# A two-layer transformer kernel: k's stacked rows issued by GpSimd, and other orders in the first step, between the layers and at the end

**Trace summary.** How to read it: one execution, slowest core, us unless ns; L and a number is a source line. 1 busy time by engine, 2 the same in 40 slices (tenths; PEclk the granted TensorE clock), 3 DMA queues, 4 the chain that set the end, 5 groups by cost and what they waited for, 6 DMA issues and landing times.

```text
span 712.9 us, 14729 instructions
## 1 busy us (share of the span) xinstructions
PE 643.9 (90%) x5630; PEld 567.6 (80%) x5630; DVE 439.1 (62%) x854; ACT 405.2 (57%) x703; POOL 339.4 (48%) x371
## 2 busy tenths in 40 slices
PE   7798779999999998787999987999999999999976
PEld 6675668999998987676887866878787978878866
DVE  4643654757565755666767766677686868564330
ACT  2225366656566656445475765757576675757522
POOL 4305628525252526247082675826547281824433
PEclk8977779999999999899899998999999999999999
DMA  7557965454545466203232543321304132320100
GB/s 212 126 101 177 182 146 123 84 135 85 135 81 139 88 153 134 59 2 100 75 89 73 165 99 111 88 81 44 110 19 118 52 96 56 85 68 10 42 26 17
DMA packets 105643, 67.50 MB, mean 95 GB/s; under 512 B 43575, under 2 KB 101465, under 8 KB 105574
## 3 DMA queue, kind: packets, MB, share of 16 engines
q1 hardware_dynamic: 95182, 53.91, 31.5%
q0 software_dynamic: 5184, 8.00, 4.8%
q10 hardware_dynamic: 5208, 4.65, 2.4%
HBM read 30.27 MB, written 7.11 MB: 52 GB/s over the span
## 4 chain that ended last, share of the span: by engine, by line
PE 37%; DVE 17%; SPq 14%; POOL 11%; DMA 8%; issue 7%; ACT 5%; ACTq 1%; POOLq 0%; DVEq 0%
PE ps L1392 10%; SPq L360 10%; PE ps L1598 8%; PE ps L1618 5%; POOL g_lo L536 3%; DVE mx L1118 3%; PE ps L1508 2%; PE ps L1435 2%; DVE z L1050 2%; SPq L344 2%; POOL qk_row L544 2%; DMA stack<-qk_h 2%; POOL stack L499 2%; DVE rs L1104 2%; DMA gate_a<-gates_scratch 2%
## 5 line engine op out<-in xcount | busy, mean ns | idle before, releaser
L536 POOL TENSOR_TENSOR g_lo<-g_y,g_hi 128x768 fp32r<-128x768 f32 x48 | 88.0, 1842 | 183.7 <-ACT g_hi L793 183.7
L1598 PE MATMUL ps<-hs,w 128*128 128x256 f32 (+1 forms) x1008 | 136.9, 291 | 6.4 <-ACT g_y L788 3.3
L1598 PEld LDWEIGHTS ps<-hs,w 128*128 128x128 f32 (+1 forms) x1008 | 127.2, 193 | 12.7 <-ACT g_y L788 6.1
L769 ACT ACTIVATE prob<-ps 128x1024 f32<-128x1024 f32 x96 | 95.0, 1024 | 39.1 <-PE ps L1542 19.6
L788 ACT ACTIVATE g_y<-ps 128x256 f32<-128x256 f32 x144 | 54.8, 383 | 71.0 <-PE ps L1598 65.9
L1618 PE MATMUL ps<-w,g_hi 128*128 128x288 f32 x576 | 91.8, 302 | 0.0
L1392 PE MATMUL ps<-wqkv,hs 128*128 128x288 f32 (+1 forms) x448 | 76.8, 325 | 8.4 <-ACT qk_row L736 7.1
L1118 DVE TENSOR_REDUCE mx<-ps 128x4 f32<-128x1024 f32 x64 | 75.1, 1220 | 13.7 <-PE ps L1508 13.7
L1618 PEld LDWEIGHTS ps<-w,g_hi 128*128 128x128 f32 x576 | 79.9, 188 | 2.6
L1392 PEld LDWEIGHTS ps<-wqkv,hs 128*128 128x128 f32 (+1 forms) x448 | 68.0, 209 | 12.7 <-ACT qk_row L736 7.5
L521 POOL TENSOR_TENSOR hs<-y,hs 128x512 fp32r<-128x512 f32 x32 | 47.8, 1493 | 37.5 <-DVE hs L1060 37.5
(11 more groups left out here) (144 smaller groups left out, 1193.5 us busy)
## 6 DMA issues: line engine op xcount, KB each, us to landing
stack<-qk_h SPq DMA_DIRECT2D x84, 126.0 KB
stack<-qk_l SPq DMA_DIRECT2D x42, 126.0 KB
stack<-qk_h POOLq DMA_DIRECT2D x40, 126.0 KB, 3.9
w_raw<-in_w SPq DMA_DIRECT2D x6, 432.0 KB, 6.1
stack<-qk_l POOLq DMA_DIRECT2D x20, 126.0 KB, 4.7
xp<-in_x SPq DMA_DIRECT2D x16, 144.0 KB, 4.6
v_scratch<-qk_row SPq DMA_DIRECT2D x16, 144.0 KB, 3.3
v_sb<-v_scratch SPq DMA_DIRECT2D x8, 288.0 KB, 5.7
```

The costliest lines, as they stand in the source:

```text
L536: pool.tensor_tensor(g_lo[:, 3 * j:3 * j + 3, :], g_y[:, (u + j) % 2, :, :], g_hi[:, 3 * j:3 * j + 3, :].bitcast(F32), ALU.subtract).then_ ...
L769: act.activation(prob[:, at:at + 2, :], ps[:, bank:bank + 2, :], ACT.Exp).then_inc(exp_done, 1)
L1598: ins = pe.matmul(ps[:, (W0, W1)[m % 2], 0:TOK], w1[0:rows, b, m * P:(m + 1) * P], hs[0:rows, 1, a, :], start=(n == 0), stop=(n == len(PAS ...
```

**Timings so far.**

- time, median of 3 runs: 719.05 us (718.5 to 722.53)
- profiled execution: 714.73 us, its span 712.9 us
- TensorE matmul busy: 643.9 us, 90%
- VectorE, ScalarE, GpSimd busy: 439.1, 405.2, 339.4 us
- granted TensorE clock, mean: 0.943
- stack issues by SyncE: 84 + 42
- stack issues by GpSimd: 40 + 20

**Computes.**

```python
# layer 0
ada = silu(c) @ ada_w + ada_b        # six parts: shift, scale, gate, twice
x = x + gate_msa * attention(modulate(layernorm(x), shift_msa, scale_msa))
x = x + gate_mlp * mlp(modulate(layernorm(x), shift_mlp, scale_mlp))   # exact gelu
# layer 1: rmsnorm in place of layernorm, rmsnorm of q and k per head,
# tanh of the gates, tanh form of gelu, the heads over a sequence's own tokens
# in layer 0 attention is among the 16 heads of one token group:
attn = einsum('nthd,ntkd->nthk', q * scale, k)      # layer 0
attn = einsum('bhqd,bhkd->bhqk', q, k)              # layer 1
```

**Change tried.** GpSimd issues k's twelve stacked rows for units 3 to 7 too, after its subtractions for the step and before the first `g_low`; SyncE keeps q's twelve. The counts that wait for them follow. Beside it: the load of w1 in the first step goes from behind `order_q` to behind the maxima's row; the second layer's gates are stored near the beginning of SyncE's step 6; the score maxima of unit 8 stand behind its step's first two row pieces and not ahead of them; ScalarE's copies of the second layer's w2 go from pieces 0, 1, 4 to pieces 4, 5 and behind the first gelu; the last unit's output is stored in two halves; and matmuls whose result nobody reads are added at two places of the last attention unit's MLP step.

```diff
--- before.py
+++ after.py
@@ -82,6 +82,8 @@
 def max_after(u, front):
 
     if layer_of(u) == 1:
+        if u == NB:
+            return (1, 2, 4, 6), 10
         return ((-1, 1, 3, 6), 9) if front else ((-1, 0, 2, 4), 6)
     return (2, 5), 8
 
@@ -223,8 +225,8 @@
         def stacked(u):
 
             if layer_of(u) == 0:
-                return stack_in[0], 16 * (STACK_DMAS * (u + 1) - 12 * min(u, 2))
-            return stack_in[u % 2], 16 * (18 * ((u - NB) // 2 + 1) + (STACK_DMAS * (NB - 1) if u % 2 == 0 else 0))
+                return stack_in[0], 16 * (STACK_DMAS + 12 * u)
+            return stack_in[u % 2], 16 * (18 * ((u - NB) // 2 + 1) + (STACK_DMAS + 12 * (NB - 1) if u % 2 == 0 else 0))
 
         def q_rows(u):
 
@@ -312,8 +314,14 @@
 
             def store_x(u):
                 to = x_mid if layer_of(u) == 0 else out
-                sp.wait_ge(x_mlp, 2 * u + 2)
-                sp.dma_start(to[u % NB].rearrange("(t p) d -> p t d", p=P), xr[:, u % 2, :, :]).then_inc(stored, 16)
+                rows = to[u % NB].rearrange("(t p) d -> p t d", p=P)
+                if u < NU - 1:
+                    sp.wait_ge(x_mlp, 2 * u + 2)
+                    sp.dma_start(rows, xr[:, u % 2, :, :]).then_inc(stored, 16)
+                else:
+                    for t in range(NT):
+                        sp.wait_ge(x_mlp, 2 * u + t + 1)
+                        sp.dma_start(rows[:, t, :], xr[:, u % 2, t, :]).then_inc(stored, 16)
 
             def store_gates(layer):
                 sp.wait_ge(rows_set, 2 * layer + 2)
@@ -395,6 +403,8 @@
                     stack_rows(X, 0)
                     stack_rows(X, 1)
                     stack_tail(X)
+                if n == 6:
+                    store_gates(1)
                 if O == 7:
                     sp.wait_ge(pj_ps, 2 * NB)
                     load_wproj(1)
@@ -419,12 +429,9 @@
                     store_x(G)
                 if 1 <= n < 6:
                     load_piece(n)
-                if n == 6:
-                    store_gates(1)
                 if is_unit(R) and layer_of(R) == 0 and n > 0:
                     stack_rows(R, 0)
-                    stack_rows(R, 1)
-                    stack_tail(R)
+                    stack_tail(R, (0,))
                 if n == 0:
                     load_w2(0)
                 if is_unit(S) and S > 0:
@@ -464,7 +471,7 @@
             v_to_dram(1)
             for n in range(0, NU + 2):
                 step(n)
-            sp.wait_ge(stored, 16 * NU)
+            sp.wait_ge(stored, 16 * (NU + 1))
 
         @block.gpsimd
         def _(pool):
@@ -597,6 +604,9 @@
                 if n == 1:
                     for c in range(3):
                         w2_low(0, c)
+                if n > 0 and is_unit(R) and layer_of(R) == 0:
+                    stack_k(R, 0)
+                    stack_k(R, 1)
                 if is_unit(O):
                     g_low(O, 0)
                 if is_unit(R) and layer_of(R) == 1:
@@ -716,7 +726,7 @@
                     act.wait_ge(ht_ps, 3 * (u - NB) + part + 1)
                 if part == 0 and u > 0:
                     act.wait_ge(*stacked(u - 1))
-                    if u in (2, 3):
+                    if 2 <= u <= NB:
                         act.wait_ge(k_rows_in, 192 * (u - 1))
                     if layer_of(u - 1) == 1:
                         act.wait_ge(*q_rows(u - 1))
@@ -888,8 +898,6 @@
                     w1_high(1)
                 if is_unit(X) and layer_of(X) == 0:
                     order_q(X, 1)
-                if n == 0:
-                    load_w1(0)
                 if second:
                     o_copy(S, 3)
                 if is_unit(O) and not is_unit(R):
@@ -901,6 +909,8 @@
                     if i >= front:
                         m = i - front
                         gelu(O, m)
+                        if G == 7 and m == 0:
+                            w2_high(1, 2)
                         if m in (3, 6):
                             g_high(O, m // 3 - 1)
                         if O == 7 and m == 5:
@@ -920,8 +930,8 @@
                             values_out(R, i - 4)
                         if i in (2, 5):
                             squares(R, i // 3)
-                        if G == 7 and i in (0, 1, 4):
-                            w2_high(1, (0, 1, 4).index(i))
+                        if G == 7 and i >= 4:
+                            w2_high(1, i - 4)
                     if n == 1 and i == 4:
                         for c in range(3):
                             w2_high(0, c)
@@ -930,6 +940,8 @@
                     if i == turn:
                         negate_max(X)
                         max_rows(X)
+                        if n == 0:
+                            load_w1(0)
                     if n == 0 and i == turn:
                         act.wait_ge(b2_chain, 2)
                         blocks_high(wproj_raw, wproj, 0, wp_in, WP_DMAS, wp_hi, 2, D)
@@ -1120,7 +1132,7 @@
             def order_k(u, part):
                 if part == 0:
                     dve.wait_ge(*stacked(u))
-                    if u in (1, 2):
+                    if u >= 1:
                         dve.wait_ge(k_rows_in, 192 * u)
                     dve.wait_ge(fill_in, 16 * 6)
                     wait(dve, sc_ps, n_chunks(u))
@@ -1619,6 +1631,11 @@
                 if part == 3:
                     ins.then_inc(f2_ps, 1)
 
+            def keep_busy(bank, count):
+
+                for _ in range(count):
+                    pe.matmul(ps[:, bank, :], ones_r[:, :], ones_r[:, :].unsqueeze(1).to_broadcast([P, 4, P]), start=True, stop=True)
+
             def step(n):
                 R, X, S, O, G = n + 2, n + 1, n, n - 1, n - 2
                 late_heads = is_unit(X) and layer_of(X) == 1
@@ -1676,6 +1693,8 @@
                 if first:
                     for g in range(4):
                         prob_v(S, g)
+                if O == NU - 1:
+                    keep_busy(S0, 10)
                 if is_unit(O):
                     pe.wait_ge(gated_done, 2 * O + 2)
                     transpose_z(O, 1)
@@ -1683,6 +1702,8 @@
                     scores(S, 7)
                 down(6)
                 down(7)
+                if O == NU - 1:
+                    keep_busy(S0, 6)
                 if second:
                     prob_v(S, 2)
                     prob_v(S, 3)
@@ -1712,11 +1733,6 @@
                     if 0 <= n < 6 and i == min(turn + 2, pieces - 1):
                         condition_piece(n, X)
 
-            def keep_busy(bank, count):
-
-                for _ in range(count):
-                    pe.matmul(ps[:, bank, :], ones_r[:, :], ones_r[:, :].unsqueeze(1).to_broadcast([P, 4, P]), start=True, stop=True)
-
             pe.wait_ge(ones_set, 1)
             keep_busy(W1, 16)
             pe.wait_ge(const_in, 16 * 4)
```

**Effect.** The kernel now needs 0.76% more time.

The changed kernel takes 724.68 us (median of 9 runs, 721.9 to 726.74) against 719.05 us: a ratio of 1.0076, 95% interval 1.0046 to 1.0105. It is slower by 5.6 us. The span of the profiled execution went from 712.9 to 720.5 us.

A forecast was written before the change was run, and what follows sets the result against it. Matmuls were taken to bound steady first-layer steps, chains of waits the start, layer change and end; 5 us lost and 19 gained gave 14 off, less about 1 for overlap: 706 us, range 698 to 715.

The forecast's parts named there:

- a net loss of 3 us: k's copies on GpSimd: 5 us lost where the second matrix is split, against perhaps 2 us gained on SyncE.
- GpSimd idles 10.09 us before g_lo, so the issues cost nothing in a later step: Later first-layer steps: twelve issues of 7.5 us go into GpSimd's 10.09 us idle gap before g_lo and cost nothing.
- A loss of 5 us in step 1, in which the second matrix is split: GpSimd idles only 0.67 us there; issues delay g_lo about 7 us and a waiting gelu about 5: 5 us lost.
- SyncE's relief, 2 us: Steady steps: SyncE has twelve fewer issues in the way of x and the gates, worth perhaps 2 us.
- w1's load later, 3 us gained: Start: w1's load shared the DMA engines with the gate's 11.18 us transfer; loading it later gains 3 us.
- The change of layers (gates stored early, maxima later), 6 us gained: First second-layer unit: gates stored earlier gain 4 us; first maxima moved to fill an idle TensorE gain 2 us.
- w2's copies behind the row copies, 6 us gained: Second layer's w2 copies held up the row copies until 6.93 us of loading landed; placed behind them, 6 us gained.
- The end, 2 us gained: Added matmuls keep the clock up for 24 matmuls that took 4.64 us; with the split store about 2 us together.
- The way named for a slower result: g_lo behind twelve issues delays the gelu 5 us in all five steps, layer-change gains vanish: about 727 us; slower 0.08.

**Why the prediction was wrong.**

It forecast 706 us, faster; 724.68 us were measured, slower by 0.76%. The main cause is that GpSimd issues k's copies, twelve in each of the steps 1 to 5, ahead of `g_lo`, its subtraction for which the next gelu waits. With the changed kernel's other edits kept and only these copies back on SyncE, the kernel took 709.57 us, 1.45% under the kernel before; with these copies alone moved to GpSimd it took 730.85 us, 1.6% over it. The forecast had put the copies at a net loss of 3 us; they cost about 16 us beside the other edits and 11.5 us alone. That is some 13 of the 19 us by which the forecast missed; the rest is gains that were put too high.

- **GpSimd idles 10.09 us before g_lo, so the issues cost nothing in a later step: the step that failed.** The gap was measured to its end, without asking when the issues can begin. They need k's low part from VectorE, which is there 4.82 us into the gap, so some 5.3 us are left for twelve issues that took 8.5 us (from 160.22 to 168.71 us). g_lo came late in each step: ScalarE's gelu waited for it 8.1, 2.2, 2.2, 3.9 and 1.3 us in steps 1 to 5. Over the span that wait rose from 3.4 to 22.2 us, and TensorE's wait for the gelu from 3.3 to 17.3 us. Steps 2 to 5 lost 6.5 us together where nothing was forecast; 4.4 us of it fell in step 4, in which GpSimd also stops, for 1.80 us, for a reason that the profile doesn't show.
- **A loss of 5 us in step 1, in which the second matrix is split.** The mechanism was right: the gelu waited 8.1 us for g_lo. The step took 46.40 for 38.24 us, 8.2 us more. It took 5.5 us more than with the copies put back on SyncE (40.93 us), and with the copies alone moved to GpSimd 7.4 us more than before (45.65 us), so the copies' part was sized nearly right. The other 2.7 us of the first comparison are there with the copies on SyncE too; in that trace the mean granted clock of this step was 0.87, and 0.96 before.
- **SyncE's relief, 2 us.** No sign of it: with all 24 copies on SyncE, steps 2 and 3 took 36.80 and 35.47 us, with twelve 37.01 and 37.00. With all 24 TensorE was busy for 36.79 and 35.42 us of these steps, so SyncE's list had nothing to give back there.
- **w1's load later, 3 us gained.** No gain is seen. The gate's transfer, which the later load was to relieve, took 10.5 to 11.2 us in three profiles with the early load and 12.8 to 14.1 us in four with the late one. The stretch up to the first mark (GpSimd's second subtraction into `hs`, at 105.80 us before) got 1.7 us longer in the traces. What the load costs in the whole time is not shown: with it alone put back the kernel took 723.64 us in one run, and the gate landed no earlier.
- **The change of layers (gates stored early, maxima later), 6 us gained.** Right in direction, 4.2 us in the traces.
- **w2's copies behind the row copies, 6 us gained.** 4.3 us; that step took 44.39 for 48.65 us, and 49.81 us in the kernel that had only the copies moved.
- **The end, 2 us gained.** The added matmuls did what was forecast: 24 matmuls took 3.16 for 4.64 us (3.14 to 3.16 us in all five kernels with the added ones, 4.64 and 4.65 us in the two without), at a mean granted clock of 1.00 for 0.63, after a stretch of 8.3 us in which TensorE was busy for 6.7 us and before for 3.3 us. The split store gave nothing: from the last addition to the end of the span it is 8.8 us in both traces. The whole stretch behind w2's copies got only 0.1 us shorter, since what lies between them took 1.4 us more.

So the gains were forecast at 17 us beside SyncE's, and all edits but the copies measured about 10 us together. The sum failed on the copies in the main. The way named for a slower result was the right one in kind: g_lo behind the issues holds up the gelu. It was put at 5 us in each of five steps with the gains at the layers lost; in truth the gains stayed and the loss fell mostly into two steps, steps 1 and 4, as it did with the copies alone moved (7.4 and 5.35 us).

A first account of the loss, that only the place ahead of g_lo costs, fell too. With the twelve issues behind that g_lo the gelu's wait was 3.8 us and the kernel still took 728.27 us, because the later g_lo, the norm behind them and a copy of VectorE became late instead; in its trace TensorE's waits for these are 8.8 us of the 21 us by which steps 1 to 5 are longer than with the copies on SyncE. With six issues on GpSimd and six on SyncE it took 720.19 us, by the ratios 14 us more than with none, though step 2 took 36.81 us, as with none; 5.8 of the 13.1 us between these two traces fall in step 4, where GpSimd stopped for 5.15 us. What is shown is that the issues on GpSimd cost the time, and, by the waits of its trace, the gelu behind g_lo as their main route in the changed kernel. How the whole cost divides among late g_lo, GpSimd's stop in step 4 and the granted clock stays open.

**What to carry to other kernels.**

An engine's idle gap is not room for new work: subtract the time until that work's own inputs are there, and compare what is left with the issue time of the whole batch. GpSimd's subtraction stood behind 8.5 us of issues here, so before handing an engine a batch, list what stands behind the batch and who waits for that; moving the batch by one place may only change the waiter. When edits are bundled, run the bundle without each large part: here a gain of 1.45% lay under a loss.

**What the runs showed of the hardware.**

- Issuing on GpSimd took 0.62 to 0.70 us for each copy in a row (12 in 7.45 us before and in 8.35 us in the changed kernel), about as long as on SyncE (0.70 to 0.79 us each). The work is not cheaper there; it only stands in another list.
- GpSimd stopped for 5.15 us between two issues of one batch with its inputs ready, in step 4 of the kernel with six issues on it. VectorE ran nothing for 3.77 us of that, so it did not hold GpSimd up then. In the three kernels with all twelve issues ahead of g_lo GpSimd stopped in the same step for 1.80 us ahead of the first issue. The cause is not shown.
- A copy of VectorE within SBUF can be held up by GpSimd. The copy of o_row took 0.23 us at its shortest. In step 2 of the kernel before it took 1.43 us and ended 0.1 us after the subtraction of GpSimd that had started 0.5 us ahead of it. It took 5.50 us when two subtractions of GpSimd ran back to back beside it, and it ended 0.1 us after them (176.06 and 175.97 us). The Trainium skill, page "SBUF — State Buffer", section "Who interferes with whom", says that VectorE's copies in a two-port mode and GpSimd share a pair of ports, and that the later one waits for the whole instruction. The trace of the kernel before agrees with that. In the longer case the copy's record starts 0.82 us ahead of the first subtraction, while GpSimd was issuing, and yet it ended behind the second; in which mode the copy ran no trace shows.
- A higher granted clock shortened a step only where nothing else was late. With twelve issues on GpSimd step 2 took 37.01 us in the changed kernel, at a mean granted clock of 1.00 (2.4 GHz), and 37.03 us with the copies alone moved, at 0.95. Its 357 matmuls took 35.52 us of busy time in the first and 36.90 us in the second, so the faster clock ended in a wait for the gelu (1.36 us) and not in a shorter step. In the kernel before, with TensorE busy throughout, steps 2 and 3 took 36.79 us at 0.95 and 35.46 us at 1.00.
